# Rotated attention in a chain of eight blocks: rotation products on VectorE, value products and weight splits between projected pieces

**Profiler page.** The page is one execution under the profiler, slowest core; times in us unless marked ns, Lnnn a source line. Parts: engine busy times, 40 slices in busy tenths (PEclk is TensorE's granted clock), DMA queues, the critical chain, the costliest instruction groups (busy, mean ns, idle before and its releaser), DMA issues. The chain is left out here.

```text
span 3376.4 us, 46857 instructions
## 1 busy us (share of the span) xinstructions
PE 2992.2 (89%) x16388; PEld 2260.9 (67%) x16388; DVE 1996.1 (59%) x5348; ACT 1551.2 (46%) x3598; POOL 1019.2 (30%) x1143
## 2 busy tenths in 40 slices
PE   6999799997999977978788767998689999989999
PEld 4777678885666645446566646775467777768887
DVE  5666587775555554233747767664678777742121
ACT  5777566664666652133222244444455555531000
POOL 3655333222444530000156640000133233322222
PEclk9999899998999987988899988999799999999999
DMA  2000301101000021203100020003100000020000
GB/s 87 2 2 1 113 32 32 32 32 63 1 2 1 2 67 64 100 7 117 66 4 4 2 101 1 1 1 119 34 1 1 1 1 1 1 103 13 13 13 13
DMA packets 65872, 105.51 MB, mean 31 GB/s; under 512 B 9315, under 2 KB 29795, under 8 KB 65509
## 3 DMA queue, kind: packets, MB, share of 16 engines
q1 hardware_dynamic: 65222, 102.41, 8.7%
q0 software_dynamic: 416, 0.10, 0.0%
HBM read 89.75 MB, written 12.85 MB: 30 GB/s over the span
## 5 line engine op out<-in xcount | busy, mean ns | idle before, releaser
L714 POOL TENSOR_SCALAR a_P<-a_P,a_rec 128x512 f32<-128x512 f32 (+3 forms) x256 | 301.5, 1190 | 350.9 <-DVE a_rec L872 350.9
L402 ACT ACTIVATE tree_value<-tree_bit,table_lut,tree_step 128x256 f32<-128x256 uint8 x496 | 275.3, 595 | 140.8 <-DVE tree_value L416 73.0
L416 DVE COPY_PREDICATED tree_value<-tree_bit,tree_value 128x256 f32<-128x256 uint8 x434 | 235.0, 547 | 133.3 <-ACT tree_value L402 104.9
L787 ACT ACTIVATE a_P<-a_P,a_low 128x384 f32<-128x384 f32 (+3 forms) x512 | 281.7, 558 | 25.0 <-DVE a_low L866 24.9
L101 PE MATMUL bank<-f_xT_hi,f_w_hi 128*128 128x512 f32 (+1 forms) x704 | 276.6, 393 | 14.0 <-DVE f_w_lo L1214 14.0
L102 PE MATMUL bank<-f_xT_hi,f_w_lo 128*128 128x512 f32 (+1 forms) x704 | 276.1, 392 | 0.0
L103 PE MATMUL bank<-f_xT_lo,f_w_hi 128*128 128x512 f32 (+1 forms) x704 | 275.7, 392 | 0.0
L1136 POOL CAST f_h_hi<-f_sg 128x512 fp32r<-128x512 f32 (+1 forms) x88 | 84.5, 961 | 587.6 <-DVE f_sg L1236 297.8
L866 DVE CUSTOM_DVE_ANT_0 a_P<-bank,a_causal 128x384 f32<-128x384 f32 (+3 forms) x512 | 222.9, 482 | 63.1 <-PE bank L949 62.6
L794 ACT ACTIVATE a_PT<-bank 128x512 f32<-128x512 f32 x320 | 174.2, 594 | 83.3 <-PE bank L960 82.6
L1236 DVE TENSOR_TENSOR f_sg<-bank,f_sg 128x512 f32<-128x512 f32 (+1 forms) x44 | 30.4, 691 | 269.4 <-PE bank L103 269.4
(11 more groups left out here) (464 smaller groups left out, 7922.7 us busy)
## 6 DMA issues: line engine op xcount, KB each, us to landing
f_w_raw<-in_f_w SPq DMA_DIRECT2D x11, 768.0 KB, 12.8
f_w_raw<-table_w SPq DMA_DIRECT2D x11, 768.0 KB, 11.2
tree_idx<-in_f_idx SPq DMA_DIRECT2D x62, 128.0 KB, 2.1
table_w<-tree_value SPq DMA_DIRECT2D x62, 128.0 KB, 1.7
x_res<-in_x SPq DMA_DIRECT2D x4, 1024.0 KB, 10.8
m_piece<-in_m_wq SPq DMA_DIRECT2D x2, 2048.0 KB, 12.1
m_piece<-in_m_wo SPq DMA_DIRECT2D x2, 2048.0 KB, 8.5
m_piece<-in_m_w_gate SPq DMA_DIRECT2D x2, 2048.0 KB, 10.4
```

The lines of the kernel that those rows point to most:

```text
L402: act.activation(prog.tree_value[(h + to) % 4][:, :], prog.tree_bit[h % 2][0][:, :], ACT.Identity, bias=prog.table_lut[:, 2 * k:2 * k + 1] ...
L416: dve.copy_predicated(prog.tree_value[(h + keep) % 4][:, :], prog.tree_bit[h % 2][bit][:, :], prog.tree_value[(h + other) % 4][:, :]).then ...
L714: last = pool.tensor_scalar(Pr[j][:, g, col:col + n], Pr[j][:, g, col:col + n], rec[:, j, i, g:g + 1], None, ALU.mult)
L787: last = act.activation(Pr[j][:, k, col:col + n], Pr[j][:, k, col:col + n], ACT.Exp, bias=low[:, j, i, k:k + 1], scale=-1.0, accum_out=tot ...
```

**Old kernel.**

| | before |
|---|---|
| median of 3 runs | 3383.57 us |
| span of the profiled execution | 3376.4 us |
| PE busy | 2992.2 us (89%) |
| DVE busy | 1996.1 us (59%) |
| ACT busy | 1551.2 us (46%) |
| POOL busy | 1019.2 us (30%) |

**Task.**

```python
def _L2_attn_ref(x, q_w, q_b, kv_w, kv_b, o_w):
    # _rope: out = xh * cos + concat([-x2, x1]) * sin, on heads of 128
    scale = HEAD_DIM ** (-0.5)
    q = (x @ q_w.T + q_b) * scale
    kv = x @ kv_w.T + kv_b
    k, v = (kv[..., :E], kv[..., E:])
    q = _rope(q)
    k = _rope(k)
    scores = jnp.einsum('bse,bte->bst', q, k)
    attn = jax.nn.softmax(scores, axis=-1)
    o = jnp.einsum('bst,bte->bse', attn, v)
    return o @ o_w.T
...
x = x + _L2_attn_ref(_layernorm(x, axis=-1), L2_attn_q_w, L2_attn_q_b, L2_attn_kv_w, L2_attn_kv_b, L2_attn_o_w)
```

**Patch.** The cosine product moves from GpSimd to VectorE, which reads the bank with the bias in one fused operation. ScalarE writes a copy of the bank with its halves swapped; VectorE multiplies it by the sine in one full-width fused operation instead of two of half width. The scale of q goes into a second trig table, `trig_q`. From batch 1 on, two value products stand between the last pieces. The value and output weights are split after the second and the fourth piece of batch 0 instead of after the eighth. The bias product takes the three-matmul form, with its operand split too. GpSimd adds the row constant to `x` one tile ahead of each score tile, and takes the roots for the next batch at the last value product; VectorE takes their statistics there too.

```diff
@@ -1369,13 +1369,13 @@
     QT, QT_raw = prog.pair(name + "_QT", [P, DC, T])
     KT, KT_raw = prog.pair(name + "_KT", [P, DC, T])
     trig = prog.sb(name + "_trig", [P, 2, T], F32)
-    flat = [prog.sb(f"{name}_flat{i}", [P, T], F32) for i in range(2)]
+    trig_q = prog.sb(name + "_trig_q", [P, 2, T], F32)
+    swap = [prog.sb(f"{name}_swap{i}", [P, T], F32) for i in range(2)]
     by_cos = [prog.sb(f"{name}_by_cos{i}", [P, T], F32) for i in range(2)]
     by_sin = [prog.sb(f"{name}_by_sin{i}", [P, T], F32) for i in range(2)]
     Pr = [prog.sb(f"{name}_P{i}", [P, T], F32) for i in range(2)]
-    wide = prog.sb(name + "_wide", [P, DC, P], F32)
-    bias = prog.sb(name + "_bias", [P, 3, DC], F32)
-    bq = prog.sb(name + "_bq", [P, DC], F32)
+    wide = [prog.sb(f"{name}_wide{i}", [P, DC, P], F32R) for i in range(2)]
+    bias = prog.sb(name + "_bias", [P, 5, DC], F32)
     bo = prog.sb(name + "_bo", [P, D], F32)
     nm = prog.sb(name + "_nm", [P, TT], F32)
     rs = prog.sb(name + "_rs", [P, TT], F32)
@@ -1387,8 +1387,8 @@
 
     ORDER = [("T", 0, tt) for tt in range(TT)] + [("qk", 0, i) for i in range(len(QK))]
     ORDER += [("vo", 0, c) for c in range(DC)] + [("const", 0, 0)]
+    ORDER += [("U", 0, tt) for tt in range(TT)]
     for b in range(NB):
-        ORDER += [("U", b, tt) for tt in range(TT)]
         for qt in range(TT):
             ORDER.append(("S", b, qt))
             if qt >= 1:
@@ -1402,7 +1402,8 @@
             ORDER += [("T", b + 1, 2), ("T", b + 1, 3)]
         ORDER.append(("PV", b, TT - 1))
         if b + 1 < NB:
-            ORDER += [("qk", b + 1, i) for i in range(len(QK))]
+            ORDER += [("qk", b + 1, i) for i in range(6)] + [("U", b + 1, 0), ("qk", b + 1, 6), ("U", b + 1, 1), ("qk", b + 1, 7),
+                                                             ("U", b + 1, 2), ("U", b + 1, 3)]
 
     BANK = {"T": lambda k: T_BANK[k], "qk": lambda k: k % 2, "vo": lambda k: 2 + k % 2, "const": lambda k: 4, "U": lambda k: 2 + k % 2,
             "S": lambda k: 4 + k % 2, "PT": lambda k: 6, "PV": lambda k: PV_BANK[k]}
@@ -1413,7 +1414,7 @@
     c_stat, c_mv, c_var, c_rstd = (prog.count(n) for n in ("stats", "mv", "var", "rstd"))
     c_xn, c_xhi, c_shift, c_init = (prog.count(n) for n in ("xn", "xT_hi", "shift", "init"))
     c_whi, c_wlo, c_vohi, c_vo = (prog.count(n) for n in ("w_hi", "w_lo", "wvo_hi", "wvo"))
-    c_cos, c_sin, c_turn, c_qkhi, c_qklo = (prog.count(n) for n in ("by_cos", "by_sin", "turned", "qk_hi", "qk_lo"))
+    c_swap, c_sin, c_turn, c_qkhi, c_qklo = (prog.count(n) for n in ("swapped", "by_sin", "turned", "qk_hi", "qk_lo"))
     c_uhi, c_max, c_pthi, c_rec = (prog.count(n) for n in ("u_hi", "row_max", "pt_hi", "rec"))
     NQK = len(QK)
 
@@ -1446,22 +1447,16 @@
             table = TableShare(prog, share, 3 * NT)
             table.begin(pool, 3)
             for kind, b, k in ORDER:
+                if kind == "S":
+                    t = b * TT + k
+                    if t == 0:
+                        pool.wait_ge(*read("const", 0, 0))
+                    pool.wait_ge(*c_xn(0, t + 1))
+                    pool.tensor_tensor(x[:, t * D:(t + 1) * D], x[:, t * D:(t + 1) * D], bo[:, :], ALU.add).then_inc(c_shift.sem, 1)
                 if kind in ("S", "PT", "PV"):
                     table.run(pool)
-                elif kind == "qk":
-                    n = b * NQK + k
-                    pool.wait_ge(*read(kind, b, k))
-                    if n >= 2:
-                        pool.wait_ge(*c_turn(0, n - 1))
-                    pool.tensor_tensor(by_cos[n % 2][:, :], flat[n % 2][:, :], trig[:, 0, :], ALU.mult).then_inc(c_cos.sem, 1)
-                elif kind == "U" and k == 0:
-                    if b == 0:
-                        pool.wait_ge(*read("const", 0, 0))
-                    for t in range(b * TT, (b + 1) * TT):
-                        pool.wait_ge(*c_xn(0, t + 1))
-                        pool.tensor_tensor(x[:, t * D:(t + 1) * D], x[:, t * D:(t + 1) * D], bo[:, :], ALU.add).then_inc(c_shift.sem, 1)
-                    if b + 1 < NB:
-                        roots(b + 1)
+                elif kind == "U" and k == TT - 1 and b + 1 < NB:
+                    roots(b + 1)
 
         @block.scalar
         def _(act):
@@ -1474,9 +1469,6 @@
                 act.wait_ge(*c_turn(0, n + 1))
                 act.activation(hi, whole, ACT.Copy).then_inc(c_qkhi.sem, 1)
 
-            act.wait_ge(*c_const(0, 32))
-            act.activation(bq[:, :], bias[:, 0, :], ACT.Copy, scale=scale).then_inc(c_init.sem, 1)
-            act.wait_ge(*c_init(0, 1))
             for kind, b, k in ORDER:
                 key = (kind, b, k)
                 if kind == "T":
@@ -1484,25 +1476,22 @@
                     act.activation(xT[0][:, :, k * P:(k + 1) * P], bank(*key)[:, :].rearrange("p (c n) -> p c n", c=DC), ACT.Copy).then_inc(c_xhi.sem, 1)
                     if b == 0 and k == TT - 1:
                         weight(0, "q")
+                        act.wait_ge(*c_const(0, 32))
+                        act.activation(trig_q[:, :, :], trig[:, :, :], ACT.Copy, scale=scale).then_inc(c_init.sem, 1)
                         weight(1, "k")
                 elif kind == "qk":
-                    n, (what, c) = b * NQK + k, QK[k]
+                    n = b * NQK + k
                     act.wait_ge(*full(*key))
                     if n >= 2:
-                        act.wait_ge(*c_cos(0, n - 1))
                         act.wait_ge(*c_sin(0, n - 1))
-                    if what == "q":
-                        last = act.activation(flat[n % 2][:, :], bank(*key)[:, :], ACT.Identity, bias=bq[:, c:c + 1], scale=scale)
-                    else:
-                        last = act.activation(flat[n % 2][:, :], bank(*key)[:, :], ACT.Identity, bias=bias[:, 1, c:c + 1])
-                    last.then_inc(J.frees(key), 1)
+                    act.activation(swap[n % 2][0:H, :], bank(*key)[H:P, :], ACT.Copy)
+                    act.activation(swap[n % 2][H:P, :], bank(*key)[0:H, :], ACT.Copy).then_inc(c_swap.sem, 1)
                     if k:
                         finish(n - 1)
                     if k == NQK - 1:
                         finish(n)
-                        if b == 0:
-                            weight(2, "v")
-                            weight(3, "o")
+                    if b == 0 and k in (1, 3):
+                        weight(2 + k // 2, "vo"[k // 2])
                 elif kind == "vo":
                     act.wait_ge(*full(*key))
                     act.activation(w["vo"][0][:, k, :], bank(*key)[:, :], ACT.Copy).then_inc(c_vohi.sem, 1)
@@ -1566,23 +1555,25 @@
                     if b == 0 and k == TT - 1:
                         weight(0, "q")
                         weight(1, "k")
-                        dve.wait_ge(*c_const(0, 32))
-                        for c in range(DC):
-                            last = dve.tensor_scalar(wide[:, c, :], prog.ones[:, :], bias[:, 2, c:c + 1], None, ALU.mult)
-                        last.then_inc(c_init.sem, 1)
+                        dve.wait_ge(*c_init(0, 1))
                 elif kind == "qk":
                     n = b * NQK + k
                     what, c = QK[k]
+                    row = 0 if what == "q" else 1
+                    turn = trig_q if what == "q" else trig
                     hi, lo, whole = rope(n)
-                    dve.wait_ge(*read(*key))
+                    dve.wait_ge(*full(*key))
+                    dve.wait_ge(*c_swap(0, n + 1))
                     if n >= 2:
                         dve.wait_ge(*c_turn(0, n - 1))
                     i = n % 2
-                    dve.tensor_tensor(by_sin[i][0:H, :], flat[i][H:P, :], trig[H:P, 1, :], ALU.mult)
-                    dve.tensor_tensor(by_sin[i][H:P, :], flat[i][0:H, :], trig[0:H, 1, :], ALU.mult).then_inc(c_sin.sem, 1)
+                    dve.scalar_tensor_tensor(by_cos[i][:, :], bank(*key)[:, :], bias[:, row, c:c + 1], turn[:, 0, :], ALU.add,
+                                             ALU.mult).then_inc(J.frees(key), 1)
+                    dve.scalar_tensor_tensor(by_sin[i][:, :], swap[i][:, :], bias[:, 3 + row, c:c + 1], turn[:, 1, :], ALU.add,
+                                             ALU.mult).then_inc(c_sin.sem, 1)
                     if k:
                         finish(n - 1)
-                    dve.wait_ge(*c_cos(0, n + 1))
+                    dve.wait_ge(*read(*key))
                     dve.wait_ge(*c_sin(0, n + 1))
                     if b and c == 0:
                         dve.wait_ge(*full("S", b - 1, TT - 1))
@@ -1590,15 +1581,23 @@
                     if k == NQK - 1:
                         finish(n)
                         if b == 0:
-                            weight(2, "v")
-                            weight(3, "o")
+                            for c in range(DC):
```

(25 more changed lines are left out.)

**Estimate beforehand.** TensorE was taken to set the time except where it waits for VectorE; gains of 30 + 11 + 4 + 2 less 4 us lost made 43 us, so 3340 us was predicted, between 3328 and 3358.

**Outcome.** Change in run time: -1.8%.

The changed kernel takes 3320.34 us (median of 4 runs, 3316.71 to 3327.34) against 3381.69 us before (median of 4 runs made beside it); the ratio is 0.9824, with an interval of 0.9808 to 0.984.

What follows compares the result with a forecast made beforehand.

Steps and rivals of the forecast that it cites:

- the 30.7 us of holes: TensorE's waits for VectorE in three holes, one ahead of the third value product of batches 1 to 3.
- The gain of batches 1 to 3: Two us of each 10.2 us hole stay, about 2 us of slow matmuls behind each go: 3 x 10 = 30 us.
- three holes of 10.2 us: TensorE's waits for VectorE ahead of the third value product, one in each of batches 1 to 3.
- slow matmuls: Matmuls behind each hole, expected to lose their slowness of about 2 us when the hole goes.
- My residue: The 2 us of each 10.2 us hole ahead of the third value product that were expected to stay.
- The first batch: The 16.7 us hole and its slow matmuls give about 11 us, the shorter bias product 4 us.
- The bias product: Claimed to shrink from 6.5 us to 2.7 us, a gain of 4 us.
- the 16.7 us hole: TensorE's wait for VectorE ahead of the product of value and output weights; with its slow matmuls to give about 11 us.
- The start: ScalarE no longer waits for the trig table before its first copy: 2 us gained.
- The losses: Output-bias additions move under the scores and GpSimd's table work slides into the projections: 4 us lost.
- The rival named in the prediction: Banks held longer add 1.5 us to each of 32 pieces, 48 us, about 3388 us; chance of slower 0.02.

**Why the prediction was right in its main cause and wrong in its size.**

**The cause.** VectorE was late, and GpSimd made it so. With GpSimd's cosine product cut to one column and all else as before, VectorE's split of a piece fell from 1.715 to 0.693 us, and the kernel from 3382.3 to 3345.5 us. With the new rotation alone (both trig products fused on VectorE, ScalarE's swapped copy, the trig table waited for later) the kernel took 3340.8 us: 41.5 of the 61 us. VectorE does more and is busy for less: 26.3 us instead of 38.9 us in a batch's stretch from first piece to first score, of which 2.8 us, the next batch's statistics, moved elsewhere.

The prediction read this mechanism from the trace: splitting a piece takes long beside GpSimd's cosine product, and short without it. The page SBUF — State Buffer of the Trainium skill, section "SBUF: two separate sides", says that a VectorE operation with two SBUF inputs and a GpSimd operation that reads SBUF take a shared pair of ports as an exclusive lock, so that the later one is blocked, not slowed in proportion. The traces agree: a split that started 0.12 us after a 1.28 us cosine product ended 0.54 us after it, and the fused product that reads a bank and one SBUF tensor kept its 0.75 us even within GpSimd's additions, where a split took 1.77 us.

What the prediction missed in the mechanism is that GpSimd's block of four additions held VectorE as well, just ahead of the holes. In the kernel before it ran at the end of each batch's pieces, and VectorE's operations beside it took 1.64 to 1.74 us instead of 0.69 us:

```profile
1860.31 6.72 POOL L1462 TENSOR_TENSOR x_res<-x_res,a_bo 128x512 f32<-128x512 f32 x4
1860.82 1.74 DVE L1589 TENSOR_TENSOR a_KT_raw<-a_by_cos,a_by_sin 128x512 f32<-128x512 f32 x1
1862.59 1.64 DVE L1581 TENSOR_TENSOR a_by_sin<-a_flat,a_trig 64x512 f32<-64x512 f32 x1
```

With the cosine product cut to one column, where this block stays, 12.9 us of the 30.7 us of holes stayed. With the new rotation alone, where it runs early in the pieces, 3.2 us stayed.

**The gain of batches 1 to 3: forecast 30 us, measured 42.5 us. This is the step that failed.** The forecast was three holes of 10.2 us, 2 us of each to stay, and 2 us of slow matmuls behind each to go.
- I left 2 us of each 10.2 us hole, a term with no row behind it. None stayed. With the value products behind all pieces again, holes of 1.5, 1.5 and 3.3 us stood there; two value products of 2.7 us each between the last pieces cover them. My residue was right for an order that the kernel no longer had: 6 us too little.
- I summed only the waits ahead of the third value product. The pieces themselves gave 6.7 us too: up to the first value product the three batches took 72.0 us, where 24 pieces at 2.72 us take 65.3 us. The waits listed among them come to 3.9 us, for a bank that ScalarE had not copied yet, since it waited for VectorE. TensorE's waits on these copies before, 1640 to 2000 us, of which 0.7 us lie in the first batch:

```profile
PE bank L101 <- ACT a_flat L1497: 3.6, 5, 0.7
...
PE bank L101 <- ACT a_flat L1495: 1.0, 2, 0.7
```

- The slow matmuls behind a hole I put at about 2 us. The two value products there took 8.1, 7.6 and 7.4 us against 5.4 us at full clock, 2.3 us on average, so 0.8 us more in all.
- Against this, the new stretches of 12 products each are not quite at full pace: 100.0 us against 97.9 us, 2.1 us less gain. The last 1.1 us are the rounding of 3 x 10.2 us and small gaps.

**The first batch: forecast 15 us, measured 18.5 us.** The bias product gave 3.75 us, as forecast at 4. The rest gave 14.7 us, where the forecast said 11. Part of that is a slip of the sum: its own terms, the 16.7 us hole and 2 us of slow matmuls less 3 us among the pieces and 3 us in the weight product, make 12.7 us and not 11. The other 2 us lie in the pieces: they took 27.0 us against 26.0 us before without the hole, so 1 us was lost and not 3. The early splits do cost two waits of 1.5 us there, but waits and slow steps of the old pieces went. The weight product took 13.7 us against 12.7 us, with one wait of 2.5 us in it: 1 us more, as the terms had it (3 us less 2 us). With the splits behind the last piece again, the hole was 11.0 us, so 5.7 us of the 16.7 us had been VectorE's lateness; of the 11.0 us, the last piece's way through ScalarE and VectorE takes about half and the splits the other half.

**The start: forecast 2 us, measured 1.4 us.** ScalarE no longer waits for the trig table ahead of its first copy.

**The losses: forecast 4 us, measured 4.0 us**, with the reason half right. The forecast put the loss on the additions, which move under the scores, and on table work among the projections. The scores of batches 0 to 2 and what follows them did lose 0.8 us, but they lose as much with the additions put back; the runs that have this loss are those that take the next batch's statistics and roots later, which was not tried by itself. The other 3.2 us are not lost in the projections but at the stage's end: GpSimd's table work ran past VectorE's last operation, and the next block started 3.4 us after it instead of 0.3 us. With the additions of the output bias back in one block ahead of the scores, where GpSimd waits anyway, these 3 us came back, 2.5 us were lost in the batches, and the kernel took 3319.7 us against 3320.3 us: the moved additions bring nothing.

**The rival named in the prediction** was that holding a bank for two half copies and VectorE's read costs 1.5 us a piece. It didn't: in batches 1 to 3 TensorE has no listed wait among the pieces: the two half copies take 1.2 us and the product 0.75 us, less than the 2.7 us in which the other bank is filled.

**What the parts are worth**, in this stage: the new rotation 41.7 us (341.8 to 300.2 us, with the 1.4 us of the start), early weight splits 6.3 us, interleaved value products 7.5 us, the shorter bias product 3.75 us (read from the two traces, not run alone), moved additions -0.5 us; together 58.7 us, and the whole change measures 58.9 us. Interleaving paid on top of the new rotation. Put into the old kernel, together with the later roots that it asked for, it brought nothing: 3381.8 us against 3378.8 us, the cosine products then queued behind GpSimd's table work, and the holes of 3.4 to 4.5 us that now stood ahead of the scores left TensorE at half clock there.

**What to carry to other kernels.**

When an operation's mean is 2.5 times that of the same shape elsewhere (1.715 against 0.69 us), look in the timeline for what another engine runs beside it before counting operations: moving work onto the busier engine shortened its busy time here. Look too at when the other engine's remaining work falls: the same four additions cost most where they met the last pieces. An order that hides a late engine brought nothing here while the engine lost ground at every piece (with the roots moved too), and 7.5 us once its pace was nearly right. A wait removed takes with it the small waits and the slow matmuls around it; a sum over the largest wait alone, less a guessed remainder, came out low.

**What the hardware showed.**

- Work spread over two engines can be slower than on one: 1.29 us of GpSimd's product per piece cost VectorE 1.0 us (a split of 1.715 instead of 0.69 us), more than the 0.75 us that the product costs VectorE itself.
- Within GpSimd's additions a VectorE split of two SBUF tensors took 1.77 us, a fused product of two SBUF tensors 1.10 us, and the fused product that reads the bank 0.74 us, as elsewhere.
- GpSimd is held as well: its table operation on 128x256 took 1.15 us alone and 1.99 us beside VectorE's operations on the pieces.
- A hole moved is not a hole removed: behind one of 4.5 us TensorE's granted clock was 0.50, the level of 1.2 GHz and not 2.4 GHz, and its matmuls started 0.43 us apart instead of 0.23 us. The page TensorE: Matmul & The Clock Gate of the Trainium skill, Part 1, names the same two levels as the idle and the busy state of the engine; the trace agrees, with steps of nearly two to one. Behind the 1.5 us waits of the changed kernel's first batch the steps stayed at 0.23 us.
- Where GpSimd ended a block last, 1.1 us behind VectorE, the next block's first operation started 2.2 us behind GpSimd's end, 3.4 us behind VectorE's; where VectorE ended last, it started 0.3 us behind it.
